# Experts on pages of routed tokens, with routing inside attention

### What does this kernel compute?

```python
def attn(x, w_q, b_q, w_k, b_k, w_v, b_v, w_o, b_o):    # 16 heads of 128
    q, k, v = (x @ w + b for w, b in ((w_q, b_q), (w_k, b_k), (w_v, b_v)))
    logits = einsum("bthd,bThd->bhtT", q, k) * rsqrt(128) - 1e10 * (1 - causal)
    return einsum("bhtT,bThd->bthd", softmax(logits), v) @ w_o + b_o

def ffn(x, gate_w, w_gate, w_up, w_down):               # 16 experts of 176
    scores = softmax(x @ gate_w.T)
    cw = zeros(tokens, 16) with the 6 largest scores of each token
    for e in range(16):
        y += cw[:, e:e + 1] * ((silu(x @ w_gate[e].T) * (x @ w_up[e].T)) @ w_down[e].T)
    return y

# x: (4, 1024, 256) float32
x = x + layernorm(attn(layernorm(x)))
x = x + layernorm(ffn(layernorm(x)))
```

### What was edited?

The expert half no longer runs every expert on every token. Each token is copied six times into a sorted buffer in HBM, each copy into a page of 128 rows that belongs to one expert, with its weight and its destination beside it; 224 pages are laid out (160 for the first three batches, 64 for the last), each computed with the weights of the expert that a table names, and each result row is scattered to its place in a buffer of six parts for each token. The parts are then summed, normalised and added to the residual, two tiles of 128 tokens at a time.

Layernorms, logits, choice of experts, ranks and slots ("routing") of the first three batches are spread over attention of the following batch, one unit of two tiles per four heads (32 steps `p`), so 12 units; the four units of the last batch lie among pages 16 to 143. The combination of the first three batches lies among pages 168 to 218, that of the last batch behind the last page. The output projection of attention now gives rows of tokens, in matmuls of 256 columns. Of the diff, its core:

```diff
+    def unit_load(self, sp, u, b, i):
+
+        sp.wait_ge(self.packed, u * 9 + 1)
+        sp.dma_start(self.rows[:], self.acc_d[b][:, bass.ds(i * TG, TG)]).then_inc(self.rows_in, DMA)
+        sp.wait_ge(self.x1_out, (u + 1) * DMA)
+        sp.dma_start(self.res[:], self.x_d[b][:, bass.ds(i * TG, TG)]).then_inc(self.rows_in, DMA)
+
+    def unit_store(self, sp, u, b, i):
+        sp.wait_ge(self.step, u * self.STEPS + 16)
+        sp.dma_start(self.x1_d[b][:, bass.ds(i * TG, TG)], self.res[:]).then_inc(self.x1_out, DMA)
...
+    def pool(self, pool, p, u):
+
+        if p in (21, 28):
+            t = int(p == 28)
+            wait_apart(pool, self.sent, (u * 12 + 6 * t + 1) * DMA, self.passed)
+            if t == 0:
+                wait_apart(pool, self.step, (u + 1) * self.STEPS, self.passed)
+                pool.tensor_copy(self.slot[:], self.slotf[:]).then_inc(self.packed, 1)
+            pool.tensor_copy(self.copies[:, :, 0:self.D], self.rows[:, t].unsqueeze(1).to_broadcast([P, TOPK, self.D])).then_inc(self.packed, 1)
+            pool.tensor_copy(self.copies[:, :, self.D].bitcast(I32), self.dest[:, t]).then_inc(self.packed, 1)
+            pool.tensor_copy(self.copies[:, :, self.D + 1].bitcast(U32), self.idx[:, t, 0:TOPK]).then_inc(self.packed, 1)
+            pool.tensor_copy(self.copies[:, :, self.D + 2], self.top[:, t, 0:TOPK]).then_inc(self.packed, 1)
+        sends = {22: (0,), 23: (1,), 24: (2,), 25: (3,), 26: (4,), 27: (5,), 29: (6, 7), 30: (8, 9), 31: (10, 11)}.get(p, ())
+        for n in sends:
+            if n == 0:
+                wait_apart(pool, self.blank_in, 8 * DMA, self.passed)
+            if n in (0, 6):
+                wait_apart(pool, self.packed, u * 9 + 6 + 4 * (n // 6), self.passed)
+            at = bass.IndirectOffsetOnAxis(ap=self.slot[:, n // 6, n % 6:n % 6 + 1], axis=0)
+            pool.indirect_dma_start(self.xs_d, at, self.copies[:, n % 6], None).then_inc(self.sent, DMA)
+        if p == 31:
+            pool.tensor_scalar(self.dest[:], self.dest[:], float(TG * P * TOPK), 0.0, ALU.add, ALU.add).then_inc(self.moved, 1)
+            wait_apart(pool, self.moved, u + 1, self.passed)
...
+    def turn(self, pe, k, u, ps, ident):
+
+        if k < 2:
+            if k == 0:
+                pe.wait_ge(self.step, u * self.STEPS + 31)
+            for t in range(TG):
+                last = pe.transpose(ps[:, t * P:(t + 1) * P], self.rows[:, t, k * P:(k + 1) * P], ident[:])
+        elif k == 2:
+            for t in range(TG):
+                for c in range(self.C):
+                    last = pe.matmul(ps[:, t * self.E:(t + 1) * self.E], self.xf[:, c, t * P:(t + 1) * P], self.gate[:, c],
+                                     start=(c == 0), stop=(c == self.C - 1))
+        else:
+            pe.wait_ge(self.step, u * self.STEPS + 40)
+            flat = self.chosen[:].rearrange("p t e -> p (t e)")
+            pe.matmul(ps[:, 0:TG * self.E], self.upper[:], flat, start=True, stop=True)
+            last = pe.matmul(ps[:, TG * self.E:2 * TG * self.E], self.ones[:], flat, start=True, stop=True)
+        return last
...
+    def done(self, dve, ins, v):
+
+        ins.then_inc(self.step, 1)
+        wait_apart(dve, self.step, v, self.passed)
+
+    def inverse_root(self, dve, v):
+
+        bits = self.rstd[:].bitcast(I32)
+        var, half, rstd = self.var, self.half, self.rstd
+        self.done(dve, dve.tensor_scalar(bits, var[:].bitcast(I32), 1, None, ALU.logical_shift_right), v + 1)
+        self.done(dve, dve.tensor_scalar(bits, bits, -1, ROOT, ALU.mult, ALU.add), v + 2)
+        for n in range(3):
+            self.done(dve, dve.scalar_tensor_tensor(out=half[:], in0=rstd[:], scalar=-0.5, in1=rstd[:], op0=ALU.mult, op1=ALU.mult), v + 3 + 3 * n)
+            self.done(dve, dve.tensor_tensor(half[:], half[:], var[:], ALU.mult), v + 4 + 3 * n)
+            self.done(dve, dve.scalar_tensor_tensor(out=rstd[:], in0=half[:], scalar=1.5, in1=rstd[:], op0=ALU.add, op1=ALU.mult), v + 5 + 3 * n)
...
+        if p == 3:
+            wait_apart(dve, self.rows_in, (u + 1) * 2 * DMA, self.passed)
+            self.moments(dve, v, rows)
+        elif p == 4:
+            self.inverse_root(dve, v + 3)
+        elif p == 5:
+            for t in range(TG):
+                last = dve.tensor_scalar(rows[:, t], rows[:, t], mv[:, t, 0:1], rstd[:, t:t + 1], ALU.subtract, ALU.mult)
+            self.done(dve, last, v + 15)
+            self.done(dve, dve.tensor_tensor(res[:], res[:], rows[:], ALU.add), v + 16)
+        elif p == 6:
+            self.moments(dve, v + 16, res)
+        elif p == 7:
+            self.inverse_root(dve, v + 19)
+        elif p == 8:
+            for t in range(TG):
...
+        elif p == 17:
+            dve.tensor_reduce(more[:], need[:], AX.X, ALU.add)
+            self.done(dve, dve.tensor_tensor(before[:], self.prior[:], need[:].unsqueeze(1).to_broadcast([P, E, E]), ALU.mult), v + 46)
+            self.done(dve, dve.tensor_reduce(start[:], before[:], AX.X, ALU.add), v + 47)
+            self.done(dve, dve.scalar_tensor_tensor(out=start[:], in0=start[:], scalar=taken[:], in1=room[:], op0=ALU.add, op1=ALU.subtract), v + 48)
+            self.done(dve, dve.tensor_tensor(shift[:], start[:], here[:], ALU.subtract), v + 49)
+            dve.tensor_tensor(later[:], later[:], self.over_experts(shift[:]), ALU.mult)
+            dve.tensor_tensor(over[:, 0], over[:, 0], shift[:], ALU.mult)
+            self.done(dve, dve.tensor_tensor(place[:], rank[:], self.over_experts(here[:]), ALU.add), v + 50)
...
+                    if at.part(s) is not None:
+                        u = at.banks(s + 1) - 1
+                        wait_apart(dve, tr_hi, at.u0 + u + 1, passed)
+                        route.evict_rest(dve, at.part(s), ps_t[:, u % 2]).then_inc(tr_lo, 1)
+                        wait_apart(dve, tr_lo, at.u0 + u + 1, passed)
+                    if at.routed:
+                        route.vector(dve, at.j * QT + s, at.unit)
...
             def project_out(at, n):
 
-                half, c = 1 - n // 2, n % 2
-
-                pe.wait_ge(work_lo, at.free(OUT, n, after=(PV, 2 * half)))
-                for h in range(2):
-                    for k, (a, z) in enumerate(PASSES):
-                        last = pe.matmul(ps_w[:, at.bank(OUT, n)], wo[a][:, h, c * P:(c + 1) * P],
-                                         aT[z][:, h, half * BANK:(half + 1) * BANK],
-                                         start=(h == 0 and k == 0), stop=(h == 1 and k == 2))
+                g = 3 - n
+                pe.wait_ge(work_lo, at.free(OUT, n, after=(PV, g)))
+                for t in range(2):
+                    for h in range(2):
+                        for k, (a, z) in enumerate(PASSES):
+                            last = pe.matmul(ps_w[:, at.bank(OUT, n), t * D:(t + 1) * D], aT[a][:, h, (2 * g + t) * P:(2 * g + t + 1) * P],
+                                             wo[z][:, h], start=(h == 0 and k == 0), stop=(h == 1 and k == 2))
...
+        def walk(eng, slots, unit, pair):
+            slots(0, 0, range(-4, 16))
+            with eng.Fori(0, units) as u:
+                for p in range(32):
+                    slots(u, 32, range(16 + p, 17 + p))
+                    unit(p, u)
+            slots(0, 0, range(144, 168))
+            slots(0, 0, range(168, 176), lambda k: pair(k, 0, "first"))
+            with eng.Fori(1, 5) as i:
+                slots(i, 8, range(168, 176), lambda k: pair(k, i, "next"))
+            slots(0, 0, range(208, 216), lambda k: pair(k, 5, "last"))
+            slots(0, 0, range(216, 218), lambda k: pair(k, 6, "over"))
+            slots(0, 0, range(218, pages + 1))
...
+            def page_load(k):
+                if k.ninth:
+                    sp.wait_ge(y_out[k.four], (k.turn4 - 1) * DMA)
+                sp.dma_start(xs[:, k.eight], xs_d[bass.ds(k.n * P, P)]).then_inc(xs_in[k.eight], DMA)
...
+            def parts_load(tile, g, t, first=False):
+                if not first:
+                    sp.wait_ge(c_step, g * CV - CV + 4 * t + 3)
+                rows = y6_d[bass.ds(tile * P * TOPK, P * TOPK)].rearrange("(p k) d -> p k d", k=TOPK)
+                sp.dma_start(y6[:, t], rows).then_inc(y6_in[t], DMA)
...
+            def scatter(k):
+                pool.wait_ge(y_ok, k.n + 1)
+                pool.sem_inc(passed, 1)
+                at = bass.IndirectOffsetOnAxis(ap=xs[:, k.eight, D:D + 1].bitcast(U32), axis=0)
+                pool.indirect_dma_start(y6_d, at, y[:, k.four], None).then_inc(y_out[k.four], DMA)
...
+            def weights(e):
+                act.wait_ge(w_in[e % 3], (e // 3 + 1) * 2 * DMA)
+                act.activation(wgu[0][:, e], raw_gu[e % 3], ACT.Copy).then_inc(w_hi, 1)
+                act.activation(wdn[0][:, e], raw_dn[e % 3], ACT.Copy).then_inc(w_hi, 1)
+
+            def slots(base, scale, span, also=None):
+                for t in span:
+                    k = Page(base, scale, t)
```

(219 more changed lines are left out.)

915 lines of the change are left out of this document (482 added, 433 removed).

### Where does the old version spend its time?

One profiled execution on the slowest core, in us unless ns is written; L12 is line 12 of the kernel. 1 busy time (PEld: TensorE's weight loads), 2 busy tenths in 40 slices (PEclk: granted clock), 3 DMA queues, 4 the chain that ended last, 5 costly groups with the idle time before them and its releaser, 6 DMA issues. The chain is left out here.

```text
span 2871.2 us, 52494 instructions
## 1 busy us (share of the span) xinstructions
PE 2737.8 (95%) x16110; PEld 2376.9 (83%) x16110; DVE 1866.8 (65%) x4333; ACT 1419.1 (49%) x2997; POOL 761.4 (27%) x920
## 2 busy tenths in 40 slices
PE   6999999999999999999999999995999999999998
PEld 6888988888888888989889888884788787787886
DVE  5766777666677666666767666664555555565565
ACT  4555555555555555555555555553343444343343
POOL 3333333333433323433333333334600000000000
PEclk9999999999999999999999999997999999999999
DMA  2000000100000010000000000003300000000000
GB/s 79 20 16 16 15 27 5 61 16 16 16 26 20 1 61 16 19 22 19 16 15 31 27 18 15 11 5 103 91 23 1 24 23 1 23 23 1 23 15 8
DMA packets 42195, 69.27 MB, mean 24 GB/s; under 512 B 3921, under 2 KB 19793, under 8 KB 41425
## 3 DMA queue, kind: packets, MB, share of 16 engines
q1 hardware_dynamic: 41936, 66.39, 7.3%
HBM read 57.98 MB, written 8.39 MB: 23 GB/s over the span
## 5 line engine op out<-in xcount | busy, mean ns | idle before, releaser
L296 POOL TENSOR_SCALAR prob<-prob,rtotal 128x1024 f32<-128x1024 f32 (+7 forms) x512 | 387.4, 757 | 1270.7 <-DVE rtotal L470 1270.7
L525 DVE TENSOR_TENSOR pTl<-ps_t,pTh 128x512 fp32r<-128x512 f32 (+3 forms) x768 | 407.6, 551 | 106.9 <-ACT pTh L399 90.8
L354 ACT ACTIVATE prob<-ps_s,least 128x1024 f32<-128x1024 f32 (+7 forms) x512 | 378.0, 738 | 109.8 <-DVE least L465 109.4
L465 DVE CUSTOM_DVE_ANT_0 ps_s<-ps_s,mask 128x1024 f32<-128x1024 f32 (+7 forms) x512 | 388.0, 758 | 25.8 <-PE ps_s L599 22.0
L399 ACT ACTIVATE pTh<-ps_t 128x512 fp32r<-128x512 f32 (+3 forms) x768 | 347.9, 490 | 71.4 <-PE ps_t L649 71.4
L649 PE MATMUL ps_t<-ident,prob 128*128 128x128 f32 x2304 | 346.8, 277 | 32.5 <-POOL prob L296 18.1
L611 PE MATMUL ps_w<-pTl,vh 128*128 128x256 f32 (+1 forms) x1280 | 359.3, 281 | 0.0
L611 PE MATMUL ps_w<-pTh,vh 128*128 128x256 f32 (+1 forms) x1280 | 353.4, 276 | 6.2 <-DVE pTl L525 5.9
L611 PE MATMUL ps_w<-pTh,vl 128*128 128x256 f32 (+1 forms) x1280 | 358.9, 280 | 0.0
L1039 DVE TENSOR_TENSOR hTl<-hid,hTh 128x512 fp32r<-128x512 f32 x178 | 138.2, 777 | 309.9 <-ACT hTh L917 309.9
L649 PEld LDWEIGHTS ps_t<-ident,prob 128*128 128x128 f32 x2304 | 260.0, 141 | 87.3 <-DVE pTl L525 41.6
(11 more groups left out here) (127 smaller groups left out, 5956.0 us busy)
## 6 DMA issues: line engine op xcount, KB each, us to landing
w_raw<-in_wqk SPq DMA_DIRECT2D x64, 256.0 KB, 3.2
e_raw<-in_moe SPq DMA_DIRECT2D x22, 384.0 KB, 3.1
wv_raw<-in_wv SPq DMA_DIRECT2D x32, 256.0 KB, 3.0
wo_raw<-in_wo SPq DMA_DIRECT2D x32, 256.0 KB, 2.7
attn<-projected SPq DMA_DIRECT2D x9, 512.0 KB, 4.2
res<-in_attn_query SPq DMA_DIRECT2D x9, 512.0 KB, 4.0
x<-in_attn_query SPq DMA_DIRECT2D x4, 1024.0 KB, 7.0
projected<-acc SPq DMA_DIRECT2D x4, 1024.0 KB, 4.8
```

Source lines behind the costliest of these rows:

```text
L296: pool.tensor_scalar(e, e, rtotal[:, r % 4:r % 4 + 1], 1.0, ALU.mult, ALU.mult).then_inc(prob_ok, 1)
L354: act.activation(prob[:, r % 4, 0:nb * n].rearrange("p (b n) -> p b n", b=nb), ps_s[:, r % 2, 0:nb, 0:n], ACT.Exp, bias=least[:, r % 4:r % ...
L465: dve.tensor_tensor_reduce(sc, sc, mask[:, T - nb * n:].rearrange("p (b n) -> p b n", b=nb), 1.0, HUGE, ALU.add, ALU.min, least[:, r % 4:r ...
L525: dve.tensor_tensor(lo, src, hi.bitcast(F32), ALU.subtract).then_inc(tr_lo, 1)
```

### How fast was the old version?

| | before |
|---|---|
| median of the runs | 2876.33 us |
| profiled execution, its own time | 2873.22 us |
| its span | 2871.2 us |
| TensorE busy | 2737.8 us (95%), 16110 matmuls |
| VectorE busy | 1866.8 us (65%) |
| ScalarE busy | 1419.1 us (49%) |
| GpSimd busy | 761.4 us (27%) |
| HBM read and written | 57.98 MB and 8.39 MB |

### What was expected?

The prediction took TensorE to bound both attention and the expert half. From 2871 us it took off 132 for the expert half and added 105 for attention: 2844 us, predicted as 2845 us, range 2730 to 2990 us.

### Did it help?

Slower: a run takes 8.8% more time than it did.

The changed kernel takes 3124.01 us, median of four runs (3118.86 to 3144.98 us), beside 2874.62 us before, slower by 249 us. The measured ratio, over all runs and not of these two medians, is 1.0881, with a 95% interval of 1.0838 to 1.0924.

What follows compares the result with a forecast made beforehand.

Steps and rivals of the forecast that it cites:

- The expert half: 224 pages replace the blocks of 19 matmuls: 767 us in place of 899, 132 us less.
- What bounds attention: In attention, TensorE was taken as the bound, busy 682.95 us of 700.
- The size of a routing unit: In attention, each of 12 units has about 60 dependent VectorE operations, about 25 us of VectorE with their own waits.
- the step that failed: In attention, VectorE's idle time absorbs about two thirds of a routing unit's work; 6.5 us a unit stays.
- TensorE's parts of a unit: In attention, the matmuls of each routing unit add 2.2 us, making about 9 us a unit with VectorE's share.
- the sum: Whole kernel: 2871 us, less 132 for the expert half, plus 105 for attention, gives 2844 us.
- the first 16 pages: Start of the expert half: they wait for weights and their splitting, about 60 us in all.
- the combination: In the expert half, the combination done among pages adds 35 us.
- the last 8 with what follows: End of the expert half: the four pairs left after the last page take 50 us.
- routing of the last batch: In the expert half, routing of the last batch adds about 50 us.
- The strongest case against: Expert half: register addressing or GpSimd's indirect scatter makes a page 3.5 us, 156 us more, 3000 us; no chance of its own.

### Why was the prediction wrong?

The forecast was 2845 us, 1% faster; the kernel takes 3124 us, 9% slower. The main cause is the routing arithmetic that VectorE does inside attention (layernorms, choice of experts, ranks and slots): with that alone left out the kernel took 2861.9 us, 262 us less. The forecast had attention 105 us longer; in the profiled execution it is 411 us longer. The expert half it had right within 7 us.

- **What bounds attention.** The prediction said that TensorE does, busy 683 of 700 us. That holds for the kernel before. It does not say how far the next engine is from taking over, and here VectorE was next: in one step of the changed kernel TensorE stood still for 2.38 us until VectorE had done its half of an eviction, which VectorE began 4.15 us after ScalarE had finished the other half.
- **The size of a routing unit.** It said 25 us of VectorE for each of the 12 units, with the wait of each operation for the one before it. One unit has 19.2 us more busy time than the same steps before, and about 54 such own waits of 0.15 us, 8 us: 27 us. With the arithmetic alone left out VectorE was busy 213 us less in attention, 17.8 us a unit, which with the 8 us makes 26 us. This term was right.
- **What of it stays: the step that failed.** It said that VectorE's idle time absorbs about two thirds, and that 6.5 us a unit stays. No row gave a reason for two thirds, and a third of 25 us would be 8.3 us, not 6.5. With the arithmetic left out the kernel took 262 us less, 22 us a unit, and attention in the profiled executions 288 us less, 24 us a unit: of 26 or 27 us, eight to nine tenths stay. That idle time was not spare. VectorE was idle for 619 us of attention before and for 806 us after, of which its new own waits, 54 of 0.15 us in each of 12 units, are an estimated 97 us. A good part of it is short waits for ScalarE's half of the same eviction, and these come again behind whatever is put between them: for one kind of eviction they were 90.8 us before and 120.7 us after, in the rows below.
- **How it is paid.** Of the 288 us, 195 us are TensorE standing still. The other 94 us are more busy time for the same 13312 matmuls, in part through the clock (below).
- **What part of it are bursts.** Leaving out two chains of 11 tiny operations a unit gave back 83 us, 3.5 us a chain, nearly the whole chain. Spreading the same layernorm work between the evictions, in place of bursts at the end of a step, gave back only 72 us, with VectorE then 90% busy in those steps. So it was not the bursts alone: steps 3 to 8 of a unit need 23 us of VectorE, and took 19 us before.
- **TensorE's parts of a unit.** It took 2.2 us for them, matmuls alone. Leaving out these transposes and matmuls as well, with their evictions, took another 80 us from attention, 6.7 us a unit: 37.5 us of TensorE's busy time, 3.1 us a unit; and in 24 places of the changed kernel the next transpose of attention waited for VectorE to evict a bank that routing had used, 39.9 us in all, which was not in the sum.
- **The rest of attention.** With VectorE's arithmetic and TensorE's parts both out, attention was still 42 us longer than before, through loads, copies, scatters and the new output projection. It was not in the sum. TensorE waited 31 us more for probabilities that GpSimd scales, once for 6.34 us because a load of weights had landed late, and was busy 13 us more. No run separates the causes.
- **The expert half.** It said 767 us; measured are 760 us, with errors that partly cancel. It gave a page 2.3 us of TensorE's own work, and 2.75 us with waits for banks and for weights addressed by a register. A page that waits for nothing takes 2.2 us: the starts of two pages below are 2.21 us apart, and no cost of the register shows. The 24 pages that have neither routing nor combination beside them took 64 us, 2.7 us each, so 2.75 us was near, but for another reason: in those 64 us TensorE waited 8.5 us for the load of a page's rows, which the forecast did not name. By its own terms the first 16 pages took 65 us (60 forecast), the 128 with routing 372 us (352 and 50), the 48 with the combination 187 us (132 and 35), and the last 8 with what follows 72 us (22 and 50). So routing of the last batch was put 30 us too high and the combination 20 us too low.
- **The strongest case against.** It named slow pages, 3.5 us each, through register addressing or GpSimd's scatter. Neither set the pace: pages 16 to 167 took 2.9 us each, and a scatter takes GpSimd about 1 us. The 48 pages with the combination did take 3.9 us each, and there TensorE waited 55.4 us for VectorE's eviction of a page. The right rival, that VectorE's work inside attention stays in full, was not given a price; at 27 us a unit in place of 6.5 it would have added 245 us to the forecast, for 3090 us.
- **The clock.** It was not in the sum. Over all of attention the granted clock was 1.00 before, 0.95 after, and 0.98 with the arithmetic left out. It fell where TensorE had stood still: in one unit, right after three steps that hold routing arithmetic, came a step with none, in which the clock was 0.50, the lower of its two levels, and TensorE, busy throughout, took 4.53 us in place of 2.60. The 94 us above is the most that can be put down to it directly; no run holds the clock and changes the rest. The loss does not need it: steps 4 and 17 of that unit ran at 1.00 and were 3.5 and 2.5 us longer.

VectorE's evictions of the low half of the transposed probabilities, from the profile's pages before and after (busy us, mean ns | idle before them, and what ended it):

```profile
L525 DVE TENSOR_TENSOR pTl<-ps_t,pTh 128x512 fp32r<-128x512 f32 (+3 forms) x768 | 407.6, 551 | 106.9 <-ACT pTh L399 90.8
```

```profile
L853 DVE TENSOR_TENSOR pTl<-ps_t,pTh 128x512 fp32r<-128x512 f32 (+3 forms) x768 | 410.0, 552 | 148.8 <-ACT pTh L729 120.7
```

The timeline of TensorE in the changed kernel, a page that waits for nothing, from its first transpose to that of the next:

```profile
2858.02 0.38 PE L1473 MATMUL bank_h<-e_ident,hid 128*128 128x128 f32 x2
...
2860.23 0.41 PE L1473 MATMUL bank_h<-e_ident,hid 128*128 128x128 f32 x2
```

And the windows of single steps of attention, step 4 before and after, where the clock is 1.00:

```profile
1275.67:1278.04 2.37, 2.33 (x16) 1.95 (x15) 1.59 (x6) 1.57 (x5) 1.74 (x2) 1.00 0.00 0
```

```profile
1493.92:1499.77 5.85, 2.53 (x14) 1.89 (x14) 4.14 (x17) 1.33 (x5) 1.73 (x2) 1.00 0.00 0
```

### What carries over to other kernels?

Idle time of an engine that hands every tile back to the busiest engine need not be a store of time. Price work that is put in its queue in full, with its own waits, step by step, and only then subtract what a step of the trace shows to be free. Count it against the length of the steps it falls in, not against the mean of the whole stretch: here steps 3 to 8 took 19 us and were given 23 us of VectorE. Long chains of tiny dependent operations are the first to be taken out of such a queue: here each operation on 128x2 numbers cost 0.16 us and then 0.15 us of waiting for itself. And a matmul of side work that takes a bank of the main work's double buffer can cost the round trip of its eviction too, here 39.9 us in 24 places.

### What did the runs show of the hardware?

A tiny operation of VectorE can take seven times its usual time. The three kinds `L226`, `L227` and `L228` of the chain are of the same size, and most of each take 160 ns. In the groups of the changed kernel's attention their means are 253, 296 and 161 ns:

```profile
L227 DVE TENSOR_TENSOR r_half<-r_half,r_var 128x2 f32<-128x2 f32 x72 | 21.3, 296 | 10.6
L226 DVE SCALAR_TENSOR_TENSOR r_half<-r_rstd 128x2 f32<-128x2 f32 x72 | 18.2, 253 | 11.3 <-DVE r_rstd L224 3.7 <-DVE r_rstd L228 0.8
...
L228 DVE SCALAR_TENSOR_TENSOR r_rstd<-r_half,r_rstd 128x2 f32<-128x2 f32 x72 | 11.6, 161 | 10.7 <-DVE r_half L227 2.5
```

The means come from a few long ones: 11 of the 72 of `L227` and 11 of the 72 of `L226`. Each of these 22 ended within 0.04 us of the end of an operation of GpSimd. So did the product at 1494.95 in step 4, which took 1.08 us and ended at 1496.03; GpSimd's timeline has an operation that was running when it began and ended at 1496.02:

```profile
1494.74 1.28 POOL L651 TENSOR_TENSOR wol<-wo_raw,woh 128x512 fp32r<-128x512 f32 x1
```

The Trainium skill, "SBUF — State Buffer", section "SBUF: two separate sides", says that VectorE and GpSimd share a pair of ports under an exclusive lock, which an operation of VectorE with two inputs in SBUF needs when GpSimd reads SBUF; the times of this pair of rows agree. Why none of the 72 of `L228`, which also reads two inputs in SBUF, was held up is not shown. It is a small part of the loss: 72 of `L227` at 0.135 us and 72 of `L226` at 0.092 us above `L228` are 16 us in all.

GpSimd's indirect scatters, of which the kernel before has none, take it 0.97 us for a page of results and 1.01 us for a copy of tokens. Steps 22 to 27 of a unit, which hold one each, are together hardly longer than before: 20.77 us in place of 20.76 in the unit shown above, 22.3 us in place of 22.2 in the mean of 11 units. Of the steps that hold two, the last of a unit is 1.3 us longer in the mean, with TensorE waiting for GpSimd's scaled probabilities; whether the scatters cause it is not shown:

```profile
L1267 POOL DMA_INDIRECT parts<-y,xs x224 | 216.7, 967 | 327.2 <-ACT y L1337 304.1
...
L157 POOL DMA_INDIRECT sorted<-copies,slot x192 | 194.3, 1012 | 51.6 <-issue 50.1
```
